# Query and key columns interleaved by head, so that one stack copy takes both halves, in a replanned step order

## Chip, cores and metric

The kernel runs on one Trainium2 chip, on 8 cores. Each core computes one of the eight batch rows (512 tokens of 256 features) with the same program; the cores exchange nothing. The time is that of the slowest core, in microseconds of device time.

## What is computed

The output is `x + linear_attention(layernorm(x)) + ffn_block(layernorm(x))`, cut here to what matters:

```python
xn = _layernorm(x)
# branch 1: 32 heads of 64
q, k, v = relu(proj(Wq)), relu(proj(Wk)), proj(Wv)
kv = einsum('bhsd,bhse->bhde', k, v)
out = einsum('bhsd,bhde->bhse', q, kv) / clip(einsum('bhsd,bhd->bhs', q, k.sum(2)), 1e-6) @ Wo + bo
# branch 2: causal softmax attention with 16 heads of 16, then 8 experts, top 2
q, k, v = (_rmsnorm(xn, w_ln1) @ W.T for W in (Wq, Wk, Wv))        # 16 heads of 16
attn = softmax(where(causal, q @ k.T / 4, -inf)); x2 = xn + (attn @ v) @ Wo.T
y = x2 + sum over the top 2 experts of share * Wd[e] @ (silu(Wg[e] @ m) * (Wu[e] @ m)),  m = _rmsnorm(x2, w_ln2)
```

## The kernel before

The program is one list of 378 steps, written out in a table (`SCHEDULE`). Each engine takes from it, in that order, the steps in which it takes part, and waits by semaphores for the step of another engine that it needs. TensorE's steps take the eight PSUM banks in turn (`ring`), so step n waits until the reader of step n-8 is done.

The steps that matter here, by their names in the table:

- `xs`, `x2T`: the normalised rows of the softmax branch and their transposition. ScalarE writes the high part `x2T_hi`, VectorE the low part `x2T_lo` (L1075). `xn`, `xT` do the same for the first branch.
- `wf`: weights of query, key and value of the softmax branch, split into `F_hi` (ScalarE, L869) and `F_lo` (VectorE, L1034).
- `qf`, `kf` with a number 0 or 1: queries and keys, transposed, 128 of the 256 columns at a time. Each is a TensorE step of 6 matmuls of 512 columns (L632) and is split into three bf16 parts in the tile `qk_parts`: ScalarE writes the first, VectorE the second (L1079, L1080), GpSimd or VectorE the third (L551, L1083).
- Stack copies (L421): the scores are one matmul with the parts stacked along the contraction, 6 x 16 rows. SyncE copies the parts from `qk_parts` into `qstack` and `kstack`, 6 copies for each of `qf` 0, `qf` 1, `kf` 0, `kf` 1. The kernel before has heads 0 to 7 in columns 0 to 127 and heads 8 to 15 in the others, and scores of heads 0 to 7 wait for the first half's 12 copies alone.
- `sa`, `sb`, `sc`: masked scores (L658, L669). VectorE takes their maxima (L1037, 56 reductions in all). `mp` splits the maxima of 8 heads in three parts (L1161 to L1165), `mx` transposes them on TensorE (L766), and three small DMAs bring them into `qstack`.
- `za`, `zb`, `zc`: the scores again, transposed and less the maxima (L663). ScalarE takes two exponentials of each, GpSimd or VectorE makes a low part, and `AV` (L796) multiplies with the values.
- `k`, `g`, `kv`, `q`, `o`, `oT`, `y`: the first branch in 8 chunks. `W` is the split of a chunk's weight, whose loads into `raw_a` SyncE issues (L388), and `wv` the same for the values; `xh` prepares `x_ones`, which `g` reads.
- `rank`, `scatter`, `jT`, `G`, `U`, `hT`, `dn`, `put`, `ew`: the experts. `scatter` (L598) is eight indirect DMAs, `ew` loads the 1.5 MB of one expert's weights (L410, L607), 23 times.

SyncE goes through the same table: at `qf` and `kf` it issues stack copies, at `W` and `wv` the next load of that weight, so a copy whose data is late holds up what stands behind it on that queue.

Of the kernel before, what the change touches and what calls it, by code (L numbers as in the profile page):

```python
# [33 lines left out]
CH = 8  # L34
# [42 lines left out]
    ln ln ln1 ln1 xs xs wv xs xs wf wf x2T x2T W xn wf xn xn xn kf qf/dve W/dve xT xT vf xh kf W/dve qf k q vf k q sa  # L77
    sb sc sb sb sb sc sc sa W W sb g sb W sa sa sa xr sa sa sb sb kv sa xb sc mp k k wv o xr o W o o q sb mx W W g sa
    sa sa sa zb/pool zb/pool sb sb sa zc/pool sc za/pool sc sa za/pool zc/pool sb za/pool sb q sa sa sc xr zb/pool
    za/pool sb sb sb sc mp zb/pool k kv oT mx wv/dve AV oT za/pool za/pool ew k fill zb zb/pool AV zb/pool za zc/pool  # L80
    o o zc g za/pool o o zb/pool AV za/pool zb oT za/pool oT kv wv/dve zb zc AV zc/pool zb/pool zb y za k za AV
    zb/pool zc/pool k za/pool za/pool AV za zb/pool ew za/pool zc/pool zb zb ew xr g ew y W W W AV AV ew q foT foT q
    yf yf rms xm W o o o k k o mT ew mT kv logits wv/dve W top g W rank q q W/dve oT oT scatter scatter scatter o o o
    o q scatter scatter scatter k scatter k scatter oT oT kv wv g y y W jT q W W G U o jT jT W/dve hT o o o places dn
    ew G U W/dve ew G U hT put jT jT oT hT dn dn ew put ew ew G U put oT kv jT k ew k q q W/dve hT g G U wv/dve dn jT
    hT put o o ew o o k k kv dn ew G ew U oT q q wv/dve put g hT ew G U res dn jT jT hT ew o ew oT o o o q dn G U ew
# [5 lines left out]
def all_steps():  # L92
# [6 lines left out]
        "wf": [("wf", n) for n in range(3)],  # L99
# [70 lines left out]
def program(nc, x, wa, wf, we, wr, w_ln1, w_ln2, bo, out, x_places, rows_store):  # L170
    with ExitStack() as ctx:
# [1166 lines left out]
```

## Time and profile before

| | |
|---|---|
| times of three runs | 280.67, 282.07, 294.97 us (median 282.07) |
| profiled execution, its own time | 280.87 us |
| span of its slowest core (core 3) | 279.1 us |
| spans of all cores | 267.9 to 279.1 us |
| TensorE busy, core 3 | 252.4 us (90%) |
| VectorE, ScalarE, GpSimd busy | 150.4, 126.1, 116.3 us |
| moved by DMA | 58.32 MB |

The span runs from the first to the last instruction of a core; 1.8 us of the execution lie outside it. A number of the table is an average over stages: in each of them something else may be the last to arrive. All views are of core 3 unless another core is named.

### The profile page before, as it was taken

What the parts mean: (1) busy time and instruction counts of PE and PEld (TensorE: products, weight loads), DVE (VectorE), ACT (ScalarE), POOL (GpSimd) and SP (SyncE); (2) the same over time, 40 slices, a digit from 0 to 9 for tenths busy, and PEclk for the clock granted to TensorE, in tenths of its full rate; (3) what the DMA queues carried; (4) which work ended last, traced back from release to release, by engine and by line L of the source; (5) the groups of instructions that cost most, each with busy time, mean ns of one, the idle gap of its engine ahead of it and who ended that gap; (6) DMA issues with size and microseconds to landing.
All of it is one profiled execution on the core that took longest, in us unless ns stands there. A gap on an engine that the chain in (4) does not pass through costs nothing.

```text
span 279.1 us, 5245 instructions; the slowest of 8 cores (267.9 to 279.1 us)
## 1 busy us (share of the span) xinstructions
PE 252.4 (90%) x2037; PEld 197.0 (71%) x2037; DVE 150.4 (54%) x383; ACT 126.1 (45%) x240; POOL 116.3 (42%) x139
## 2 busy tenths in 40 slices
PE   0599899998999999999099999999999999899956
PEld 0389689787989899999098635695866765663645
DVE  4768899897889663997022533232530520122164
ACT  2865324895999974662022333243232321142310
POOL 7748763893663870316421312501370222036110
PEclk9999999999999999999659999999999999999999
DMA  5999983303957589465260588998899899986043
GB/s 140 257 95 239 235 205 96 80 2 73 308 138 196 183 363 280 152 227 189 84 132 0 152 242 327 327 312 328 198 340 346 276 313 322 360 312 271 5 148 104
DMA packets 22007, 58.32 MB, mean 209 GB/s; under 512 B 4336, under 2 KB 13808, under 8 KB 19040
## 3 DMA queue, kind: packets, MB, share of 16 engines
q1 hardware_dynamic: 17872, 31.26, 41.2%
q0 software_dynamic: 3104, 26.17, 27.1%
q10 hardware_dynamic: 1008, 0.58, 0.7%
q8 instruction: 16, 0.26, 0.4%
q14 instruction: 7, 0.06, 0.1%
HBM read 50.10 MB, written 4.69 MB: 196 GB/s over the span
## 4 chain that ended last, share of the span: by engine, by line
PE 63%; DMA 15%; DVE 13%; issue 4%; ACT 1%; SPq 1%; POOL 1%; DVEq 0%
PE ring L632 24%; PE ring L841 11%; DMA qk_parts<-we,weight_row 11%; PE ring L637 7%; PE ring L856 6%; DVE minus_max L1037 4%; PE ring L796 3%; DMA qstack<-qk_parts 2%; PE ring L663 2%; PE ring L642 2%; PE ring L658 2%; PE ring L669 2%; PE ring L848 1%; SPq L421 1%; DVE o L1128 1%
## 5 line engine op out<-in xcount | busy, mean ns | idle before, releaser
L869 ACT ACTIVATE exps_vf<-ring 128x512 f16<-128x512 f32 (+2 forms) x108 | 57.6, 702 | 29.7 <-PE ring L841 15.1
L591 POOL TENSOR_TENSOR exps_vf<-exps_vf 128x512 f16<-128x512 f32 x28 | 32.1, 1173 | 14.9 <-ACT exps_vf L869 14.7
L585 POOL TENSOR_TENSOR Wa_lo<-raw_a,Wa_hi 128x512 fp32r<-128x512 f32 x17 | 21.6, 1282 | 39.6 <-ACT Wa_hi L869 39.6
L1280 DVE TENSOR_TENSOR exps_vf<-ring,exps_vf 128x512 f32<-128x512 f32 (+1 forms) x12 | 8.3, 691 | 52.4 <-PE ring L841 48.0
L1037 DVE TENSOR_REDUCE minus_max<-ring 128x1 f32<-128x512 f32 (+3 forms) x56 | 25.3, 527 | 1.8 <-PE ring L669 1.8
L632 PE MATMUL ring<-k_hi,x_ones_hi 128*128 128x256 f32 x64 | 19.8, 309 | 6.4 <-DVE k_lo L1094 6.4
L616 POOL DMA_INDIRECT rows_store<-kstack,number_of x12 | 11.7, 976 | 30.8 <-ACT kstack L869 28.8
L869 ACT ACTIVATE Wa_hi<-raw_a 128x512 fp32r<-128x512 f32 x24 | 14.7, 650 | 12.4 <-PE ring L632 5.5
L632 PE MATMUL ring<-k_lo,x_ones_hi 128*128 128x256 f32 x64 | 19.1, 299 | 0.0
L632 PE MATMUL ring<-k_hi,x_ones_lo 128*128 128x256 f32 x64 | 19.1, 299 | 0.0
L632 PE MATMUL ring<-Wa_hi,xT_hi 128*128 128x256 f32 x64 | 18.7, 293 | 0.0
L869 ACT ACTIVATE kstack<-ring,share_of 128x256 f32<-128x256 f32 (+1 forms) x12 | 5.7, 474 | 28.6 <-PE ring L856 19.8
L869 ACT ACTIVATE k_hi<-ring 128x512 fp32r<-128x512 f32 x16 | 9.6, 614 | 19.5 <-PE ring L632 12.1
L632 PE MATMUL ring<-Wa_lo,xT_hi 128*128 128x256 f32 x64 | 18.1, 282 | 0.0
L632 PE MATMUL ring<-Wa_hi,xT_lo 128*128 128x256 f32 x64 | 18.1, 282 | 0.0
L632 PEld LDWEIGHTS ring<-k_hi,x_ones_hi 128*128 128x128 f32 x64 | 13.3, 207 | 6.7 <-issue 6.5
L637 PE MATMUL ring<-kv,q 128*128 128x130 f32 x128 | 16.9, 278 | 0.0
L1094 DVE SCALAR_TENSOR_TENSOR k_lo<-ring,k_hi 128x512 fp32r<-128x512 f32 x16 | 10.7, 684 | 11.3 <-issue 7.5
L637 PEld LDWEIGHTS ring<-kv,q 128*128 128x128 f32 x128 | 15.5, 191 | 1.5 <-issue 1.2
L841 PE MATMUL ring<-spare,exps_vf 128*64 128x512 f32 x32 | 14.5, 596 | 1.7 <-DMA qk_parts<-we,weight_row 1.0
L869 ACT ACTIVATE q<-ring 128x512 f32<-128x512 f32 x16 | 9.7, 606 | 13.3 <-PE ring L632 13.3
L841 PE MATMUL ring<-qk_parts,exps_vf 128*64 128x512 f32 x32 | 14.6, 599 | 0.0
(237 smaller groups left out, 729.0 us busy)
## 6 DMA issues: line engine op xcount, KB each, us to landing
raw_a<-wa SPq DMA_DIRECT2D x32, 256.0 KB
spare<-we SPq DMA_DIRECT2D x2, 1536.0 KB, 8.7
qk_parts<-we SPq DMA_DIRECT2D x2, 1536.0 KB
exps_vf<-we SPq DMA_DIRECT2D x2, 1536.0 KB, 7.9
x_places<-empty_row SPq DMA_DIRECT2D x1, 1560.0 KB, 14.3
kstack<-qk_parts SPq DMA_DIRECT2D x12, 128.0 KB, 7.1
qstack<-qk_parts SPq DMA_DIRECT2D x12, 128.0 KB, 6.5
qstack<-we SPq DMA_DIRECT2D x1, 1536.0 KB, 6.3
```

What stands on the lines that cost most here:

```text
L585: last = nc.gpsimd.tensor_tensor(Wa[1][:, c % 2, j, :], raw_a[:, j, :], Wa[0][:, c % 2, j, :].bitcast(F32), ALU.subtract)
L591: last = nc.gpsimd.tensor_tensor(lo, ex[:, Z_AT[s] % ER, :], hi, ALU.subtract)
L616: pool.indirect_dma_start(out=rows_store, out_offset=bass.IndirectOffsetOnAxis(ap=number_of[rows, j:j + 1], axis=0), in_=yb[rows, j % YR], ...
L632: last = nc.tensor.matmul(to, left(a, c), right(b, c), start=n == 0, stop=n == len(pairs) - 1)
L637: last = nc.tensor.matmul(to, left(c), right(c), start=c == 0, stop=c == blocks - 1)
L796: last = nc.tensor.matmul(to[:, at:at + FV], pT[a][:, p % 2, left:left + P], vf[:, kb, 2 * p + n, :, :], start=kb == 0 and a == 0, stop=kb ...
L841: last = nc.tensor.matmul(to[half, :], jT[:, u % JR, c, half], expert_weight(j, n, DC)[:, c, :], start=c == 0, stop=c == DC - 1)
L856: last = nc.tensor.matmul(to[half, 0:D], hT[:, u % 2, i * P + a * BT:i * P + (a + 1) * BT], expert_weight(j, 2, IC)[:, i, :], start=i == 0 ...
L869: return nc.scalar.activation(to, src, func, **kw)
L1037: return nc.vector.tensor_reduce(to, src, AX.X, ALU.max, negate=True)
L1094: last = nc.vector.scalar_tensor_tensor(k[1][:, at, :], src.rearrange("p (t n) -> p t n", t=2), 0.0, k[0][:, at, :].bitcast(F32), ALU.max, ...
L1280: last = nc.vector.tensor_tensor(hidden[rows, j % 2, :], src[rows, :], hidden[rows, j % 2, :], ALU.mult)
```

## The change

The weight columns of query and key are laid out on the host so that columns 0 to 127 hold the even heads and columns 128 to 255 the odd ones. The two halves of `qk_parts` stand side by side, so the 16 rows of a part go to the stack in one copy: 12 copies of 256 KB with rows of 2 KB in place of 24 of 128 KB with rows of 1 KB. All heads now wait for all 12. The weight of the keys is loaded ahead of that of the queries, a TensorE step that reads `x2T` waits for the two halves of it one by one, five early loads move behind the query copies, and the table of steps is a new one.

```diff
@@ SCHEDULE (all lines differ; the first)
-    ln ln ln1 ln1 xs xs wv xs xs wf wf x2T x2T W xn wf xn xn xn kf qf/dve W/dve xT xT vf xh kf W/dve qf k q vf k q sa
+    ln ln ln1 ln1 xs xs xs xs wf x2T x2T wf W/dve xn xn xn xn wf kf kf xT xT qf wv/dve xh qf xr xr vf W k k W/dve vf
@@
-        "wf": [("wf", n) for n in range(3)],
+        "wf": [("wf", n) for n in (1, 0, 2)],
@@
+LAST_SPLIT = [s for s in ORDER if s[0] in ("qf", "kf")][-1]
@@
-        fqk = qk_parts[:].bitcast(BF16).rearrange("p (n b a s) -> p n b a s", n=2, b=2, a=PARTS)
+        fqk = qk_parts[:].bitcast(BF16).rearrange("p (n a b s) -> p n a b s", n=2, a=PARTS, b=2)
@@
-            def stack_qk(n, b):
-                s = ("kf" if n else "qf", b)
+            def stack_qk(n):
+                kind = "kf" if n else "qf"
                 sp.wait_ge(ones_set, FH // 2)
-                heads = slice(b * GH, (b + 1) * GH)
                 for a, g in sorted((a, g) for g, a in enumerate((Q_PARTS, K_PARTS)[n])):
-                    w.on(("act", "dve", LOW[s])[a], s)
-                    to = (qstack, kstack)[n][g:STACK:6, heads, :]
-                    sp.dma_start(to, fqk[:, n, b, a, :]).then_inc(stacks_in[b], 16)
+                    for b in range(2):
+                        w.on(("act", "dve", LOW[(kind, b)])[a], (kind, b))
+                    sp.dma_start((qstack, kstack)[n][g:STACK:6], fqk[:, n, a]).then_inc(stacks_in, 16)
@@
-            load_piece(0, 2)
-            sp.dma_start(wf_o[:], wf[3]).then_inc(wf_in[3], 16)
-            sp.dma_start(bias[:], bo.partition_broadcast(P)).then_inc(bias_in, 16)
-            sp.dma_start(w2[:], w_ln2.partition_broadcast(P)).then_inc(w2_in, 16)
-            sp.dma_start(raw_r[:], wr).then_inc(r_in, 16)
+            def later_loads():
+                load_piece(0, 2)
+                sp.dma_start(bias[:], bo.partition_broadcast(P)).then_inc(bias_in, 16)
+                sp.dma_start(wf_o[:], wf[3]).then_inc(wf_in[3], 16)
+                sp.dma_start(w2[:], w_ln2.partition_broadcast(P)).then_inc(w2_in, 16)
+                sp.dma_start(raw_r[:], wr).then_inc(r_in, 16)
@@
-                if kind == "qf":
-                    stack_qk(0, s[1])
-                elif kind == "kf":
-                    stack_qk(1, s[1])
+                if s == ("qf", 1):
+                    stack_qk(0)
+                elif s == ("kf", 1):
+                    stack_qk(1)
...
+                if s == LAST_SPLIT:
+                    later_loads()
@@ products(), called for qf, kf and vf with halves_of="x2T"
+                    if halves_of:
+                        w.on("dve", (halves_of, c))
@@
-                    w.on("dve", ("x2T", 1))
                     w.on("dve", ("wf", n))
@@
-                    pe.wait_ge(stacks_in[h // GH], STACKED)
+                    pe.wait_ge(stacks_in, STACKED)
@@ by_heads(), on the host
-        halves = m.reshape(D, 2, GH, FD).transpose(0, 1, 3, 2).reshape(D, D)
+        halves = m.reshape(D, GH, 2, FD).transpose(0, 2, 3, 1).reshape(D, D)
```

VectorE's program at the start of the softmax branch, from the rows on `xs` on. Before:

```order
L1068 TENSOR_SCALAR xn<-x_rows,moments,scales 128x256 x2
L1034 TENSOR_TENSOR F_lo<-exps_vf,F_hi 128x512 x2
L1075 SCALAR_TENSOR_TENSOR x2T_lo<-ring,w,x2T_hi 128x512 x2
L1034 TENSOR_TENSOR F_lo<-exps_vf,F_hi 128x512
L1079 SCALAR_TENSOR_TENSOR exps_vf<-ring,qk_parts 128x512
```

The same place of the changed kernel:

```order
L1071 TENSOR_SCALAR xn<-x_rows,moments,scales 128x256 x2
L1037 TENSOR_TENSOR F_lo<-exps_vf,F_hi 128x512
L1078 SCALAR_TENSOR_TENSOR x2T_lo<-ring,w,x2T_hi 128x512 x2
L1037 TENSOR_TENSOR F_lo<-exps_vf,F_hi 128x512
L1037 TENSOR_TENSOR Wa_lo<-raw_a,Wa_hi 128x512
```

One of the two weight splits moved from ahead of `x2T_lo` to behind it.

SyncE's queue from the load of the second and third weight pieces to the last stack copy. Before:

```order
L388 DMA raw_a<-wa 128x512 x2
L432 DMA wf_o<-wf 128x512
L433 DMA bias<-bo 128x256
L434 DMA w<-w_ln 128x256
L435 DMA raw_r<-wr 128x16
L394 DMA raw_a<-wa 128x512
L395 DMA last_row<-wa 128x256
L388 DMA raw_a<-wa 128x512
L421 DMA kstack<-qk_parts 16x8x512 x6
L421 DMA qstack<-qk_parts 16x8x512 x6
L388 DMA raw_a<-wa 128x512
L421 DMA kstack<-qk_parts 16x8x512 x6
```

(one load and six more `qstack` copies follow). The same queue of the changed kernel:

```order
L389 DMA raw_a<-wa 128x512 x2
L420 DMA kstack<-qk_parts 16x8x1024 x6
L395 DMA raw_a<-wa 128x512
L396 DMA last_row<-wa 128x256
L420 DMA qstack<-qk_parts 16x8x1024 x6
L389 DMA raw_a<-wa 128x512
L433 DMA bias<-bo 128x256
L434 DMA wf_o<-wf 128x512
L435 DMA w<-w_ln 128x256
L436 DMA raw_r<-wr 128x16
```

The copies are twelve, the value loads (which wait for the step `wv`) stand between those of the keys and those of the queries, and the five early loads stand behind them.

VectorE's program around the first scores, from the last steps ahead of them to the second `mp`. Before:

```order
L1094 SCALAR_TENSOR_TENSOR k_lo<-ring,k_hi 128x512
L1037 TENSOR_REDUCE minus_max<-ring 128x1 x3
L1037 TENSOR_REDUCE minus_max<-ring 128x2
L1037 TENSOR_REDUCE minus_max<-ring 128x1 x6
L1037 TENSOR_REDUCE minus_max<-ring 128x2 x2
L1037 TENSOR_REDUCE minus_max<-ring 128x1 x14
L1116 COPY kv<-ring 64x2x65 x2
...
L1094 SCALAR_TENSOR_TENSOR k_lo<-ring,k_hi 128x512 x2
...
L1164 CAST m_parts<-bias 128x32
```

The changed kernel:

```order
L1097 SCALAR_TENSOR_TENSOR k_lo<-ring,k_hi 128x512 x2
L1119 COPY kv<-ring 64x2x65 x2
L1040 TENSOR_REDUCE minus_max<-ring 128x1 x12
L1040 TENSOR_REDUCE minus_max<-ring 128x2 x2
L1040 TENSOR_REDUCE minus_max<-ring 128x1 x8
...
L1097 SCALAR_TENSOR_TENSOR k_lo<-ring,k_hi 128x512
L1040 TENSOR_REDUCE minus_max<-ring 128x1 x11
L1164 CAST m_parts<-minus_max 128x32
```

The two `k_lo` of the second chunk and the copy of `kv` stand ahead of the first maximum now, and one `k_lo` of the third chunk ahead of the second `mp`.

## Rows read from the trace of the kernel before

**Rows 1.** Spans of the cores: span, mean granted TensorE clock.

```profile
core 2: 276.6 us, clock 0.981
core 3: 279.1 us, clock 0.981
...
core 7: 267.9 us, clock 1.000
```

**Rows 2.** Waits of TensorE: line, awaited instruction, us in total, times, longest.

```profile
PE ring L632 <- DVE k_lo L1094: 6.4, 1, 6.4
PE ring L632 <- DVE x2T_lo L1075: 1.8, 1, 1.8
...
PE ring L766 <- DVE m_parts L1165: 1.3, 1, 1.3
PE ring L658 <- DMA qstack<-qk_parts: 1.2, 1, 1.2
```

**Rows 3.** Waits of TensorE for the stack copies, cores 2 and 6.

```profile
PE ring L658 <- DMA qstack<-qk_parts: 3.5, 1, 3.5
...
PE ring L658 <- DMA qstack<-qk_parts: 3.0, 1, 3.0
```

**Rows 4.** Core 2 after that wait: PE, PEld, DVE, ACT, POOL busy, PEclk, DMA.

```profile
32.00:36.00 4.00, 3.99 (x21) 2.65 (x22) 3.47 (x9) 1.15 (x2) 2.13 (x2) 0.57 1.11 204
```

**Rows 5.** TensorE of core 2 in order of time: the second `mx`.

```profile
67.65 0.23 PE L766 MATMUL ring<-ident,m_parts 128*96 128x128 bf16 x1 [1.22 <-DVE m_parts L1165]
```

**Rows 6.** ScalarE and VectorE in order of time at the start: start, duration.

```profile
8.97 1.14 ACT L869 ACTIVATE F_hi<-exps_vf 128x512 fp32r<-128x512 f32 x2
10.01 1.24 ACT L869 ACTIVATE x2T_hi<-ring,w 128x512 fp32r<-128x512 f32 x2
9.62 1.29 DVE L1034 TENSOR_TENSOR F_lo<-exps_vf,F_hi 128x512 fp32r<-128x512 f32 x2 [1.03 <-ACT F_hi L869]
10.83 1.40 DVE L1075 SCALAR_TENSOR_TENSOR x2T_lo<-ring,w,x2T_hi 128x512 fp32r<-128x512 f32 x2
```

**Rows 7.** TensorE in order of time: matmuls of 512 columns, two early, two later.

```profile
12.88 0.63 PE L632 MATMUL ring<-x2T_lo,F_hi 128*128 128x512 f32 x1
13.31 0.63 PE L632 MATMUL ring<-x2T_hi,F_lo 128*128 128x512 f32 x1
...
16.36 0.40 PE L632 MATMUL ring<-x2T_lo,F_hi 128*128 128x512 f32 x1
16.59 0.39 PE L632 MATMUL ring<-x2T_hi,F_lo 128*128 128x512 f32 x1
```

**Rows 8.** Stretches, columns as in Rows 4; the last two are DMA share and GB/s.

```profile
8.00:10.00 2.00, 1.59 (x7) 1.35 (x8) 0.97 (x3) 2.00 (x4) 1.35 (x3) 1.00 0.97 268
18.00:20.00 2.00, 2.00 (x15) 1.87 (x15) 1.93 (x4) 1.78 (x5) 0.29 (x1) 1.00 0.79 26
26.00:28.00 2.00, 2.00 (x17) 1.95 (x16) 1.97 (x3) 1.65 (x2) 1.93 (x2) 1.00 1.12 234
80.00:90.00 10.00, 10.00 (x151) 9.18 (x151) 8.95 (x17) 9.98 (x22) 4.21 (x4) 1.00 0.50 120
```

**Rows 9.** SyncE's stack issues: ns min/median/max, first and last start.

```profile
L421 SPq DMA_DIRECT2D kstack<-qk_parts x12: 547/582/681, 16.1 to 28.0; - x12
L421 SPq DMA_DIRECT2D qstack<-qk_parts x12: 547/583/820, 20.0 to 33.3; - x12
```

**Rows 10.** DMA issues: number, KB each, median us to landing.

```profile
kstack<-qk_parts SPq DMA_DIRECT2D x12, 128.0 KB, 7.1
```

**Rows 11.** VectorE in order of time: the first maxima, the second `mp`.

```profile
30.81 11.37 DVE L1037 TENSOR_REDUCE minus_max<-ring 128x1 f32<-128x512 f32 x26 [0.80 <-PE ring L669]
...
64.00 0.19 DVE L1165 TENSOR_TENSOR m_parts<-bias,m_parts 128x32 bf16<-128x32 f32 x1
```

**Rows 12.** ScalarE in order of time, during the scatters.

```profile
138.10 0.60 ACT L869 ACTIVATE k_hi<-ring 128x512 fp32r<-128x512 f32 x1 [7.35 <-remote]
```

**Rows 13.** GpSimd in order of time: the low part of `x_ones`.

```profile
23.96 2.39 POOL L568 TENSOR_TENSOR x_ones_lo<-fo,x_ones_hi 128x1020 fp32r<-128x1020 f32 x1
```

More of the change, by code:

```diff
@@ L76 @@
 SCHEDULE = """
-    ln ln ln1 ln1 xs xs wv xs xs wf wf x2T x2T W xn wf xn xn xn kf qf/dve W/dve xT xT vf xh kf W/dve qf k q vf k q sa
[L78 to L86, printed above, removed]
@@ new lines @@
+    zb/pool sb sb sa sb mp oT za/pool oT zc/pool k kv mx wv/dve AV zb zb za/pool zc/pool za g AV zb zb/pool za/pool
+    ew fill o o AV za zc/pool ew zc k o o zb kv zb/pool za/pool wv za AV zc/pool oT oT za/pool za/pool k AV zb zb zc
+    za za/pool y zb/pool zb/pool AV zb/pool za za zc/pool zb ew y g AV AV foT q foT ew q ew W W yf yf rms xm ew o o o
+    o k k mT mT kv W W W wv logits top g rank q q res scatter W/dve oT oT o o scatter o o k k kv scatter scatter
+    scatter scatter scatter oT oT q g scatter q wv y y W jT o W/dve o W G U jT W/dve o hT jT o places dn ew ew put G
@@ L330, in program @@
         xj_in, put = [sem(f"xj_in{n}") for n in range(XR)], [sem(f"put{n}") for n in range(YR)]
-        stacks_in, m_in = [sem(f"stacks_in{b}") for b in range(2)], [sem(f"m_in{b}") for b in range(2)]
+        stacks_in, m_in = sem("stacks_in"), [sem(f"m_in{b}") for b in range(2)]
         tile_summed, tile_added = sem("tile_summed"), sem("tile_added")
@@ L401, in load_expert @@
                 elif j in (0, 1):
-                    for b in range(2):
-                        sp.wait_ge(stacks_in[b], STACKED)
+                    sp.wait_ge(stacks_in, STACKED)
                     sp.wait_ge(m_in[1], 16 * PARTS)
@@ L549, in _ @@
                     w.on("dve", s)
-                    middle, low = (fqk[:, int(kind == "kf"), s[1], a, :] for a in (1, 2))
+                    middle, low = (fqk[:, int(kind == "kf"), a, s[1], :] for a in (1, 2))
                     last = nc.gpsimd.tensor_tensor(low, rest_f[s], middle, ALU.subtract)
@@ L907, in step @@
                 elif kind in ("qf", "kf"):
-                    last = copy(fqk[:, int(kind == "kf"), s[1], 0, :], src, scale=FD ** -0.5 if kind == "qf" else 1.0)
+                    last = copy(fqk[:, int(kind == "kf"), 0, s[1], :], src, scale=FD ** -0.5 if kind == "qf" else 1.0)
                 elif kind == "vf":
@@ L1077, in step @@
                 elif kind in ("qf", "kf"):
-                    p = [fqk[:, int(kind == "kf"), s[1], a, :] for a in range(PARTS)]
+                    p = [fqk[:, int(kind == "kf"), a, s[1], :] for a in range(PARTS)]
                     link(nc.vector.scalar_tensor_tensor(rest_f[s], src, FD ** -0.5 if kind == "qf" else 1.0, p[0], ALU.mult, ALU.subtract))
```

21 lines of the change are left out of this document (12 added, 9 removed).

## The prediction

> **What bounds the kernel now.** I read the spans of the cores first: they run from 267.9 us to 279.1 us, so the time is made by the worst of eight and not by a typical one [rows 1]. Core 7 has nearly no waits. Core 3, the slowest, is 11.2 us longer. Its waits of TensorE show why: 6.4 us in one piece, while ScalarE stood still for 7.35 us in the middle of the scatters, on something outside the core's engines that the profile calls remote [rows 2, 12]. The change has no part in that. Next come the waits that lie where the change is: 1.8 us for `x2T_lo` before the first `kf`, 1.2 us for the stack copies, 1.3 us for `m_parts` before the second `mx` [rows 2]. On cores 2 and 6 the stack wait is 3.5 and 3.0 us [rows 3], and behind it the granted clock of core 2 is 0.57 for 4 us, which is near the lower of its levels, 1.2 instead of 2.4 GHz: its matmuls take about twice as long there, so some 1.7 us more are lost [rows 4, 7]. Between the waits TensorE's matmuls stand back to back, so what counts is how much TensorE work is done by when, and which other engine stops it. From the first score to the second `mp` that is VectorE: 26 maxima take 11.37 us, and the stretch from 30.81 to 64.19 us holds 56 of them [rows 11].
>
> **The change, part by part.**
>
> *The start.* Before, ScalarE splits two weights (1.14 us from 8.97) and then makes `x2T_hi`; VectorE splits two (1.29 us, from 9.62) and then makes the two `x2T_lo`, 10.83 to 12.23; TensorE begins at 12.29 [rows 6]. With one split ahead, `x2T_lo` begins about 0.6 us sooner, at 10.2, and since `kf` 0 now waits for the first half only, TensorE starts when that is written, 0.7 us later: 10.95. The three matmuls on the first half last 3 x 0.43 = 1.3 us [rows 7], to 12.25, and the second half should be there by 11.8. Gain 1.3 us; bounds 0.6 (only the split counts) and 1.8 (the whole wait). The host layout, the sum of the products and the number of all instructions but the DMAs are as before, and cost nothing.
>
> *TensorE up to the first score.* Ahead of it now stand 4 `kf`/`qf` steps of 6 matmuls, and `vf`, `k` of chunk 0 and `k` of chunk 1, six steps worth 6 matmuls of 512 columns each, then `g` (worth 12.4) and `kv`. That is 24 + 36 + 12.4 = 72.4 matmuls at the later pace of 0.23 us [rows 7] = 16.7 us, with 1.8 us for the transpositions `xT` and the small matmuls of `kv`, both of which I take at about 0.9 us, and about 1.8 us for some nine matmuls at the slow pace at the start (9 x 0.2): 20.3 us, so the first score could start at 31.3. Before it starts at 30.3 on core 3 with 3.8 us less work done (`g` and `kv` of chunk 0 come after it there).
>
> *Are the stacks there by then?* The copies are half as many, and an issue takes about 0.65 us from one to the next (the first six `kstack` copies fill the time from 16.1 to the first `qstack` copy at 20.0) [rows 9]. The key copies begin when both `kf` are split, about 16 us, and end near 20. Then SyncE waits for `wv`, which VectorE does after `qf` 0, about 20.5, so the query copies are issued from 21.3. Their last needs GpSimd's low part of `qf` 1, which stands behind `x_ones_lo`, 2.39 us [rows 13]: 19.8 + 1.2 + 2.4 + 1.2 = 24.6, issued by 25.2. What the queue carries from 16 us is 3.15 MB of copies and 0.39 MB of values. At the 234 GB/s of the time when the old copies flowed [rows 8] that is 15.1 us, the end at about 31.5 with a start at 16.4; at the 268 GB/s that loads in 2 KB rows reached it is 13.2 us, the end at 29.6. There is another gain: before, in 18 to 20 us, DMA engines were busy for 0.79 and moved 26 GB/s [rows 8], with the early small and broadcast loads in the queue, and these now stand behind the copies. I take 30.0, between the two and nearer the faster, as the rows are 2 KB now; the wait is then 0, with bounds 0 and 1.5 us. So 1.2 us go on core 3 and 3.5 on core 2, with its slow clock.
>
> For rows inside SBUF the Trainium skill (DMA: Bandwidth & Descriptors, section "Why small descriptors are slow (HBM only)") says that SBUF to SBUF transfers don't suffer from small descriptors. By that rule the longer rows bring nothing and the end stays near 31.5, within 0.2 us of the first score. The trace has only mixed stretches, 234 GB/s with copies and 268 without, so it doesn't settle it.
>
> *VectorE from the first score to the second `mx`.* Its work there loses two `k_lo` and a copy of `kv`, gains one `k_lo` and loses a wait of 1.0 us that one `g` between two scores caused: with 0.65 us for a `k_lo` and 0.6 for the copy, 33.4 - 0.6 - 0.65 - 1.0 = 31.2 us. From 31.8 (the first score plus its 0.45 us) the second `mp` ends at 63.0 to 63.3. TensorE needed 64.3 - 30.3 - 1.3 = 32.7 us for this stretch before; without `g` and `kv` (3.8) and with what it takes on (1.9, below) it is 30.8, so it would be there at 62.1. It waits about 1 us again, and the second `mx` runs at 63.4 instead of 64.3 on core 3. But one more `k` step (1.4 us) and half an `oT` (0.5) are done by then. The gain at this point is thus 0.9 + 1.9 = 2.8 us on core 3. It is less than the 1.3 + 1.2 + 1.3 of the three waits because VectorE takes over as the last. On core 2, where the second `mx` comes at 67.65 [rows 5], it is 6 us.
>
> *Later.* The steps done by the last `AV` are the same in both tables, and so is the rest. In 80 to 90 us ScalarE is busy for 9.98 of 10 [rows 8], so it could hold back a faster TensorE. The new table puts ScalarE's second `oT` copy and second `k` copy of this stretch ahead of the second `mx`, where before they lay behind it: some 1.2 us less for it to do, at about 0.6 each. So I cost it at 0, with bounds 0 and 1.5. The later loads of `bias`, `wf_o`, `w2` and the third piece are used long after they land (GpSimd's `xb` may wait for `bias` some us, and the first that needs it is the first `mp`, behind 28 maxima). In the expert part the order of `dn` and of the `ew` behind it changes by a few us each way; `G` steps follow the `dn` that frees their buffer by at least as much TensorE work as the tightest does now. 0, bounds -1 and +1.5. The scatters are as before, with one GpSimd addition (`res`) ahead of them instead of later, while it waits for `rank`.
>
> **Sum.** Core 3: 279.1 - 2.8 = 276.3; with the 1.8 us outside the span 278.1, against the profiled execution's own 280.87. Two of the three runs lie close on its two sides, 280.67 and 282.07, so I do not shift it: **278.2 us**.
>
> **The rivals.**
>
> *A. The worst core changes.* If the 7 us stop in the scatters is rare and the time is usually made by the cores that wait for the stacks, the gain is theirs: core 2 goes from 276.6 to about 270.6, and the slowest to 272 to 274, time 272 to 276. For it: these waits and the clock behind them stand on several cores at once. Against it: without the stop, the profiled execution would have been 278.4.
>
> *B. The gain is used up later,* by ScalarE in 66 to 100 us or by the experts' weights, whose loads run close to the DMA engines' limit: 280 to 282.5. For it: ScalarE's 9.98 of 10. Against it: core 7 has the same ScalarE work and ends 8.7 us before core 2 [rows 1], so neither holds it at core 2's pace.
>
> *C. The stacks come late, slower than before.* All 16 heads now hang on the last of 12 copies, behind `wv` on SyncE and `x_ones_lo` on GpSimd, where before 8 heads hung on half of them. If `x_ones_lo` or `wv` slips by 2 us and the landing takes 8 us on a crowded die, a little over the median of 7.1 [rows 10], the last is in at 35.5: a wait of 4 us, 1.7 us for the clock. The change loses from a landing at about 34 on, where the wait eats the 2.8 us; at 35.5 the time is 284, at 39 over 288.
>
> *D. The longer rows do nothing* for the rate (the rule above): 278.4 at most, inside the forecast.
>
> **Chances.** Forecast, 276.5 to 280: 0.50 (D is in it). A: 0.26. B: 0.15. C: 0.09, half of it over 2%. The range 272 to 283.5 leaves out the tail of A and most of C's. About 2% is what a measurement of this kernel can tell from no change: faster means below 276.4, which is A, 0.27; slower above 287.7, 0.05; between, 0.68.
>
> **What the new profile would show.** TensorE's first `kf` at 11 us instead of 12.3; no wait for a stack copy, or under 1 us, on all cores, and no lowered clock behind it; first score at 31 to 32 us; the second `mx` at 63 to 64 on all cores, behind a wait of about 1 us for `m_parts`; a stop of ScalarE of several us in the scatters on some core. Wrong would be: a first score after 34, or a lead of 2 to 3 us at the second `mx` that is gone by the last `AV` near 99.5.

## The result, and the profile after

The changed kernel takes 293.67 us (median of four runs, 290.04 to 308.0), the kernel before in the same session 287.77 us (280.67 to 294.97). In some executions of either kernel one die shows a lower granted clock and the time is some per cent longer; the ratios leave these out, and where a profiled execution was such, its end of TensorE is marked * below and is not to be read. The ratio is 1.036, 95% interval 1.0185 to 1.054: **slower**, as the whole interval lies above 1, while its lower end does not show a full 2%. Forecast had been 278.2 us and no worse than 283.5. The profiled execution took 290.04 us.

The spans of the cores come first, as in [rows 1]: core, span, mean granted clock.

```profile
core 0: 288.0 us, clock 0.970
core 1: 278.6 us, clock 0.993
core 2: 279.5 us, clock 0.982
core 3: 288.3 us, clock 0.974
...
core 7: 278.4 us, clock 0.994
```

The fastest core needs 278.4 us; before, only core 3 needed more than that, 279.1 [rows 1]. So this is no matter of one bad core. What TensorE of core 3 waited for (the answer to [rows 2]; us in total, times, longest):

```profile
PE ring L637 <- DVE k_lo L1097: 6.0, 2, 4.8
PE ring L824 <- DVE marks L1223: 3.1, 1, 3.1
...
PE ring L769 <- DVE m_parts L1168: 2.1, 1, 2.1
...
PE ring L663 <- DMA qstack<-qk_parts: 1.5, 1, 1.5
...
PE ring L637 <- DVE x2T_lo L1078: 0.8, 1, 0.8
```

And on core 0, the answer to [rows 3]:

```profile
PE ring L663 <- DMA qstack<-qk_parts: 4.3, 1, 4.3
PE ring L824 <- DVE marks L1223: 3.1, 1, 3.1
```

Two rows are news: the stack wait is there on all cores (1.5 to 4.3 us), and a wait of 3.1 us for `marks`, which the kernel before did not have, is there on all eight. To place them I cut TensorE's timeline of every core at the same marks, since the time itself is the maximum over eight cores with stops of several us that come and go. Medians over the cores, us:

| | before | after |
|---|---|---|
| first `kf` | 11.9 | 11.2 |
| first score | 30.5 | 35.4 |
| first score to second `mx` | 34.0 | 34.2 |
| second `mx` to last `AV` | 38.1 | 37.5 |
| last `AV` to `rank` | 18.6 | 21.7 |
| `rank` to first `G` | 22.9 | 23.7 |
| first `G` to last `dn` | 111.4 | 112.7 |
| last `dn` to the end of TensorE | 13.3 | 12.5 |
| end of TensorE | 271.4 | 278.8 |

The loss stands in two places: 4.9 us at the first score and 3.1 us ahead of `rank`. (Medians of parts do not add up exactly.) The first varies between executions: in two later runs whose program is the same up to the first scores it was 6.6 and 6.5 us.

**The first place.** SyncE's issues of the copies on core 3, as in [rows 9]:

```profile
L420 SPq DMA_DIRECT2D kstack<-qk_parts x6: 547/604/680, 16.0 to 19.4; - x6
L420 SPq DMA_DIRECT2D qstack<-qk_parts x6: 548/586/695, 22.3 to 25.6; - x6
```

and the DMA in stretches (columns of [rows 4]; the last two are DMA share and GB/s):

```profile
16.00:18.00 2.00, 2.00 (x11) 1.68 (x10) 1.97 (x4) 1.33 (x3) 1.64 (x2) 1.00 0.29 72
18.00:20.00 2.00, 2.00 (x15) 1.84 (x15) 1.97 (x6) 2.00 (x5) 0.91 (x2) 1.00 1.05 308
...
22.00:24.00 2.00, 2.00 (x19) 2.00 (x19) 2.00 (x2) 1.16 (x3) 1.64 (x2) 1.00 1.07 236
...
30.00:32.00 2.00, 2.00 (x19) 2.00 (x19) 0.69 (x1) 0.77 (x2) 0.37 (x1) 1.00 1.08 233
```

The engines are full from 18 us on and move 213 to 308 GB/s in each stretch of 2 us, 213 to 253 in five of the seven up to 32 us. The last query copy was issued at 25.6 and took 8.4 us to land. TensorE was not ready early either:

```profile
25.81 0.35 PE L637 MATMUL ring<-k_hi,x_ones_hi 128*128 128x256 f32 x1 [1.18 <-DVE k_lo L1097]
34.15 0.38 PE L663 MATMUL ring<-kstack,qstack 96*128 96x384 bf16 x2 [1.46 <-DMA qstack<-qk_parts]
```

Without the 1.46 us it would have begun its first score at 32.7. On the median core that point is 33.3: of the 4.9 us, 2.8 are TensorE's own work ahead of the scores and 2.1 the wait for the stacks.

What the wait costs does not end with it. On core 0, behind 4.3 us of it, the granted clock falls to 0.50 (1.2 GHz), and again behind the wait for `marks`:

```profile
36.00:38.00 2.00, 0.44 (x3) 0.30 (x4) 0.00 (x0) 0.00 (x0) 0.00 (x0) 0.50 1.08 354
38.00:40.00 2.00, 2.00 (x11) 1.14 (x9) 1.60 (x5) 0.00 (x0) 1.69 (x1) 0.50 0.44 152
132.00:134.00 2.00, 1.91 (x15) 1.62 (x16) 1.52 (x11) 1.90 (x4) 0.00 (x0) 0.50 0.22 66
```

Cores 1, 4 and 5 have the first of these too, behind waits of 2.4, 2.6 and 1.8 us. These four need 34.9 to 35.7 us from the first score to the second `mx`, the other four 33.3 to 33.5. In the kernel before, three cores had it (35.6 against 34.0). So the new order is 0.5 to 0.8 us shorter there at full clock, which the median of 34.2 hides. And on core 0, one of the two slowest, `rank` to the first `G` takes 27.1 us, where four cores without the second fall take 23.2.

**The second place.** VectorE and GpSimd of core 3 in order of time, start and duration, ahead of `rank`:

```profile
119.49 3.76 POOL L588 TENSOR_TENSOR Wa_lo<-raw_a,Wa_hi 128x512 fp32r<-128x512 f32 x3 [5.98 <-ACT Wa_hi L872]
...
122.42 0.87 DVE L1217 CAST top_f<-top_at 128x32 f32<-128x32 uint32 x1
123.21 1.41 POOL L583 TENSOR_TENSOR wv<-raw_a,last_row 128x256 f32<-128x256 f32 x2
123.32 1.35 DVE L1219 TENSOR_TENSOR chosen<-experts,top_f 128x32 f32<-128x32 f32 x2
124.58 2.34 POOL L625 TENSOR_TENSOR acc<-acc,xn 128x1024 f32<-128x1024 f32 x1
124.70 2.23 DVE L1222 TENSOR_TENSOR gap<-top 128x4 f32<-128x4 f32 x1
126.86 0.18 DVE L1223 TENSOR_TENSOR marks<-chosen 128x32 bf16<-128x32 f32 x1
```

and the same steps of the kernel before:

```profile
119.55 0.18 DVE L1214 CAST top_f<-top_at 128x32 f32<-128x32 uint32 x1
119.77 0.29 DVE L1216 TENSOR_TENSOR chosen<-experts,top_f 128x32 f32<-128x32 f32 x2
120.10 0.17 DVE L1219 TENSOR_TENSOR gap<-top 128x4 f32<-128x4 f32 x1
```

`gap` handles four numbers per row. It took 0.17 us before and 2.23 now, and it ends when GpSimd's `res` (L625) ends: 124.70 + 2.23 = 126.93, 124.58 + 2.34 = 126.92. `top_f` ends with the weight splits (123.29 and 123.25) and `chosen` with `wv` (124.67 and 124.62). The three grow by 0.69, 1.06 and 2.06 us, 3.8 in all, and the wait for `marks` is 3.1 us.

The Trainium skill (SBUF — State Buffer, section "Who interferes with whom") says that a VectorE operation with two inputs in SBUF contends with a GpSimd instruction that reads SBUF for one pair of ports, a lock held for the whole instruction, and it names casts among those with one input that can contend too. The three ends above agree, that of the cast `top_f` with them.

### The profile page after: what moved, and what is told of

It reads as the page before. It is cut to its first block, busy times and chain, and to the rows that moved or that the text cites. A ratio compares the mean times of both kernels' runs of the same rounds, so it can differ in the third digit from the quotient of the medians.

```text
span 288.3 us, 5238 instructions; the slowest of 8 cores (278.4 to 288.3 us)
## 1 busy us (share of the span) xinstructions
PE 256.4 (89%) x2037; PEld 198.5 (69%) x2037; DVE 152.4 (53%) x382; ACT 126.3 (44%) x240; POOL 115.6 (40%) x140
## 4 chain that ended last, share of the span: by engine, by line
PE 58%; DMA 17%; DVE 13%; ACT 5%; issue 3%; another core or an unknown queue 2%; POOL 2%; SPq 0%; ACTq 0%; DVEq 0%
PE ring L637 24%; PE ring L844 10%; DMA exps_vf<-we,weight_row 7%; PE ring L642 6%; PE ring L859 6%; DMA rows_store<-kstack,number_of 4%; DMA qstack<-qk_parts 3%; PE ring L668 3%; PE ring L799 2%; ACT exps_vf L872 2%; PE ring L647 2%; DVE minus_max L1040 2%; PE ring L674 2%; PE ring L663 1%
## 5 line engine op out<-in xcount | busy, mean ns | idle before, releaser
L872 ACT ACTIVATE exps_vf<-ring 128x512 f16<-128x512 f32 (+3 forms) x108 | 57.5, 708 | 33.0 <-PE ring L844 20.9
L594 POOL TENSOR_TENSOR exps_vf<-exps_vf 128x512 f16<-128x512 f32 x25 | 28.8, 1180 | 16.9 <-ACT exps_vf L872 16.9
L588 POOL TENSOR_TENSOR Wa_lo<-raw_a,Wa_hi 128x512 fp32r<-128x512 f32 x16 | 20.6, 1304 | 37.1 <-ACT Wa_hi L872 36.9
L1040 DVE TENSOR_REDUCE minus_max<-ring 128x1 f32<-128x384 f32 (+3 forms) x56 | 25.5, 530 | 1.3 <-PE ring L674 1.3
L1172 DVE TENSOR_TENSOR exps_vf<-exps_vf 128x512 f16<-128x512 f32 x15 | 11.6, 792 | 8.1 <-ACT exps_vf L872 8.1
L844 PE MATMUL ring<-exps_vf 128*64 128x512 f32 x56 | 14.7, 594 | 1.4 <-DMA exps_vf<-we,weight_row 1.4
```

The source lines that it names most:

```text
L588: last = nc.gpsimd.tensor_tensor(Wa[1][:, c % 2, j, :], raw_a[:, j, :], Wa[0][:, c % 2, j, :].bitcast(F32), ALU.subtract)
L594: last = nc.gpsimd.tensor_tensor(lo, ex[:, Z_AT[s] % ER, :], hi, ALU.subtract)
L844: last = nc.tensor.matmul(to[half, :], jT[:, u % JR, c, half], expert_weight(j, n, DC)[:, c, :], start=c == 0, stop=c == DC - 1)
L872: return nc.scalar.activation(to, src, func, **kw)
L1040: return nc.vector.tensor_reduce(to, src, AX.X, ALU.max, negate=True)
L1172: last = nc.vector.tensor_tensor(lo, ex[:, Z_AT[s] % ER, :], hi, ALU.subtract)
```

## Experiments

All are cut at the same marks; medians over the eight cores, us. "Before" on their chips had medians of 281.70 (first four runs), 282.78 (next four), 278.99 (next three) and 293.05 (the last, from 279.83 to 309.9 and so of little use). A ratio stands where one could be formed.

| kernel | first score | to second `mx` | last `AV` to `rank` | end of TensorE | time, ratio to before |
|---|---|---|---|---|---|
| before | 30.5 | 34.0 | 18.6 | 271.4 | |
| after | 35.4 | 34.2 | 21.7 | 278.8 | 293.67, 1.036 |
| `res` and `wv` away | 37.1 | 35.5 | 20.5 | 283.1 | 293.94 |
| before, `res` and `wv` early | 31.5 | 34.0 | 18.6 | 275.4 | 283.88, 1.011 |
| before, 12 copies | 40.8 | 37.7 | 18.6 | 285.9* | 297.18 |
| after, 24 copies | 33.3 | 38.1 | 21.7 | 281.6 | 294.63 |
| before, start part | 30.8 | 34.1 | 18.6 | 270.5 | 281.83 |
| after, queries sooner | 33.3 | 34.3 | 21.7 | 279.9 | 290.76, 1.029 |
| before, five loads later | 29.0 | 38.1 | 18.6 | 275.6* | 290.48 |
| after, splits as before | 37.0 | 35.8 | 18.5 | 280.2 | 294.64, 1.026 |
| after, both repairs | 32.8 | 34.2 | 18.5 | 280.6* | 282.04, 1.009 |
| before, start part and four loads | 29.1 | 34.5 | 18.6 | 270.0 | 279.62, 0.9975 |
| both repairs, `g` behind scores | 33.5 | 42.1 | 18.5 | 280.2 | 290.72, 1.044 |
| both repairs, loads after landing | 33.2 | 37.9 | 18.5 | 277.2 | 288.16 |

In the run with both repairs TensorE of cores 0 to 3 ended at 272.9 to 277.0, where a median of 274 to 275 had been expected.

**The whole layout alone, and the layout undone.** Edits: the kernel before with the twelve copies and nothing else; the changed kernel with

```diff
-                pe.wait_ge(stacks_in, STACKED)
+                pe.wait_ge(stacks_in[h // GH], STACKED)
-                sp.dma_start((qstack, kstack)[n][g:STACK:6], fqk[:, n, a]).then_inc(stacks_in, 16)
+                sp.dma_start(to, fqk[:, n, b, a, :]).then_inc(stacks_in[b], 16)
```

> The kernel before with the layout and the 12 copies of 256 KB alone; table, loads and x2T waits as before. Theory G (gate): what makes the first score late is that all heads hang on the last copy, whose parts VectorE and GpSimd finish at 28 to 29.5 us here: first score at 34 to 36 us on all cores instead of 29.3 to 32.0, second `mx` 3 to 4 us later, time +3 to +5 us. Rival R (rate): rows of 2 KB and half the issues make up for it: first score at 31.5 or earlier, time within 1 us.

> The changed kernel with the old layout: 24 copies of 128 KB, scores of heads 0 to 7 wait for the first half only; the new table, the moved loads and the x2T waits stay. Theory G: the first score hangs on the queries' first half, whose copies SyncE can issue only behind 12 key copies (0.65 us each from 16 us, so to 24 us) and the value loads: issued 24.8 to 28.7, landed by 32 to 34; first score 33 to 34.5 us, somewhat earlier than the 34.1 to 37.6 of the changed kernel, time -1 to -2 us against it. Rival R: with 12 more issues and rows of 1 KB the stacks come later still, first score at 36 or more.

With twelve copies in the old order, TensorE of core 3 shows:

```profile
41.04 0.59 PE L656 MATMUL ring<-kstack,qstack 96*128 96x512 bf16 x1 [10.70 <-DMA qstack<-qk_parts]
```

The wait is 10.0 to 13.1 us on the eight cores; the query copies were issued from 30.69 us, when the second half of the queries was ready. So the single gate is a real cost, twice what was expected of it (40.8 for 34 to 36), and the new table hides some 5 us of the 10.

With 24 copies in the new order the first score comes at 33.3 on the median core, without a stack wait on any. That is the very time at which TensorE was ready in the changed kernel, so the gate of twelve copies costs 2.1 us there and the work moved ahead of the scores the other 2.8. The end of TensorE did not gain, but not because of the second half's copies: these landed by 33.8 to 36.8 us and no core waited for them. It is the five later loads that came late, from 33 us on behind 24 issues. On core 3:

```profile
42.54 1.15 ACT L874 ACTIVATE Wa_hi<-raw_a 128x512 fp32r<-128x512 f32 x2 [5.50 <-DMA raw_a<-wa]
44.22 0.39 PE L639 MATMUL ring<-k_hi,x_ones_hi 128*128 128x256 f32 x1 [2.98 <-ACT q L874]
```

ScalarE's `q` stands behind those weight splits. Seven cores have such a wait of TensorE, 2.0 to 3.0 us, and need 37.4 to 39.1 us from the first score to the second `mx`; core 5 has none and needs 34.9. The run with the five loads later (38.1) and the one with the loads after the landing (37.9), below, show the same.

**The start alone.** Edit, on the kernel before: key weights first, one split behind `x2T`, halves one by one.

```diff
-    ln ln ln1 ln1 xs xs wv xs xs wf wf x2T x2T W xn wf xn xn xn kf
+    ln ln ln1 ln1 xs xs wv xs xs wf x2T x2T wf W xn wf xn xn xn kf
```

> The kernel before with one edit: the key weights are loaded and split first, the split of the query weights stands behind `x2T`, and the steps on `x2T` wait for its two halves one by one. Layout, 24 copies and all later steps stay as before. Theory G (the loss comes from the wait of all heads for twelve late copies): the first `kf` on TensorE comes 0.9 to 1.3 us earlier than in the kernel before on every core, the first score 0.3 to 1.3 us earlier, and from there all stretches are as before; time 0 to 1.3 us under the kernel before, so no difference that can be told at this noise. Rival (the early start crowds the DMA queues and costs what it gains): the first score at 30.3 to 31.4 us as before or later.

The first `kf` comes at 11.1 instead of 11.9, but the first score at 30.8 against 30.5. The rival holds in its result: TensorE arrives sooner and waits for `qstack` instead, 0.8 to 4.7 us on seven cores (3.00 on core 3, against 1.2 before). The copies, not TensorE, set the first score on most cores of the kernel before as well (five of eight wait there).

**The query copies issued sooner.** Edit: `xh` and the first `wv` moved behind the second `qf`.

```diff
-    ... qf wv/dve xh qf xr xr vf W k k
+    ... qf qf wv/dve xh xr xr vf W k k
```

> The changed kernel with the steps `xh` (GpSimd's `x_ones_lo`, 2.4 us) and the first `wv` moved behind the second half of the queries, so that on GpSimd, VectorE and SyncE nothing stands between the key copies and the query copies. Theory Q (the copies come late because of what stands ahead of their issue): the query copies are issued from about 20 us instead of 22.3, the last lands at 31.5 to 33 instead of 33.3 to 37, and the first score is at 32.5 to 33.5 us on the median core instead of 35.3. Rival R (the DMA engines are full from 18 to 35 us, and the bytes set the end): the issue is earlier, the landing takes longer by the same amount, and the first score stays within 0.7 us of that of the changed kernel. Time under Q 1.5 to 2.5 us below the changed kernel.

They were issued from 20.6 us on core 3, and the first score came at 33.3 instead of 35.4, with a stack wait on four cores only. Core 3 and its landings (least, median, longest):

```profile
32.51 0.38 PE L663 MATMUL ring<-kstack,qstack 96*128 96x384 bf16 x2
...
DMA to landing us min/median/max: 5.9/6.9/7.9
```

Theory Q holds: 2.1 us, or 3.7 against the two other executions with the order of the changed kernel. The value loads (0.39 MB) that stood between key and query copies now stand behind them.

**`g` behind the scores,** to see the landing unhidden.

```diff
-    W/dve vf xr g k k kv xb sb sb sb sa sa sb sb wv q W
+    W/dve vf xr k k xb sb sb sb sa sa g sb sb kv wv q W
```

> The changed kernel with both repairs and with `g` and `kv` of chunk 0 back behind the first scores, as in the kernel before. TensorE is then ready for the first score at about 29 us, so the first score shows when the twelve copies have landed, not hidden by other work. The prediction said 30.0; the runs so far say 31.5 to 33.5. If it is TensorE's own work ahead that made the first score late in the run with the query copies sooner (no wait on four cores there), the first score is now up to 3 us earlier, at 30 to 31. If the copies hold it, it stays at 31.5 to 33.5 behind a wait of 2.5 to 4 us for `qstack`, and the slow clock may follow.

TensorE of core 3, and its DMA and clock around the wait:

```profile
33.72 0.58 PE L663 MATMUL ring<-kstack,qstack 96*128 96x384 bf16 x2 [4.51 <-DMA qstack<-qk_parts]
```

```profile
16.00:18.00 2.00, 2.00 (x14) 1.78 (x13) 1.35 (x3) 1.56 (x3) 1.32 (x2) 1.00 0.01 3
...
32.00:34.00 2.00, 0.28 (x2) 0.14 (x3) 0.00 (x0) 0.00 (x0) 0.00 (x0) 0.65 1.08 348
34.00:36.00 2.00, 2.00 (x11) 1.13 (x9) 0.00 (x0) 0.00 (x0) 1.53 (x1) 0.50 1.01 364
```

The copies are in at 32.8 to 34.3 us on the eight cores, behind waits of 4.0 to 4.8 us, and the granted clock is 0.50 after that (1.2 GHz). The copies hold the first score, as the second case of the expectation said. The stretch behind it is 8 us longer, and that is the edit's own doing: `k_hi` of chunk 1 is written into the buffer that `g` of chunk 0 reads, VectorE's `k_lo` waited 14.61 us for it, and the first maxima stand behind `k_lo` in VectorE's order. With `g` ahead of the scores, as in the run with both repairs, TensorE is ready at 31.9 to 33.8 us and six of eight cores have no stack wait, so there the work ahead holds it as much as the copies do.

**Loads only after the copies have landed.**

```diff
             def later_loads():
+                sp.wait_ge(stacks_in, STACKED)
```

> The changed kernel with both repairs and one more edit: SyncE waits until all twelve stack copies have landed before it issues the five later loads (in the changed kernel and in the run with both repairs they are issued from 26 us on, while the query copies are in flight). Theory B (the loads share the DMA engines with the copies and make them late by the loads' own bytes, some 0.8 MB or 3 us at 230 to 250 GB/s): the copies land by 30.5 to 31.5 us, no core waits for `qstack`, and the first score is at 31.9 to 32.8 us on all cores, set by TensorE's own work. Rival (the twelve copies alone fill the time): landing at 33 as in the run with `g` behind the scores, first scores at 32 to 35 as with both repairs. The loads then come at 32 to 38 us, and ScalarE may wait for the third weight piece or GpSimd for `bias`, 1 to 4 us, so that the first `mx` may be later than 15.2 us behind the first score. Time 0.5% either way of the run with both repairs, 1 to 2% over the kernel before.

On core 3 the DMA engines are full from 18 to 30 us and then free:

```profile
18.00:20.00 2.00, 2.00 (x12) 1.72 (x11) 1.65 (x4) 0.87 (x2) 0.74 (x1) 1.00 1.02 302
...
28.00:30.00 2.00, 2.00 (x19) 2.00 (x18) 0.00 (x0) 0.71 (x2) 1.92 (x3) 1.00 1.04 228
30.00:32.00 2.00, 2.00 (x19) 2.00 (x19) 0.69 (x1) 0.89 (x2) 0.95 (x1) 1.00 0.41 82
```

The seven stretches from 18 to 32 us move 302, 259, 230, 223, 231, 228 and 82 GB/s, 3.11 MB in all, which is the twelve copies (3.15 MB) and nothing else. They were in by 31.8 on core 3, when SyncE went on, and by 34.4 on the last core (last issue plus longest landing); the first score stayed at 33.2 and five cores still waited 1.2 to 1.6 us. The rival holds: the loads were not what made the copies late. The five loads then came late themselves (on core 3 a wait of GpSimd of 4.83 us for `bias`, and of ScalarE of 3.7 us for a weight), and the second `mx` with them.

**The router's place: GpSimd's work as before.** Edit: the three splits and `wv` of this stretch where the old table has them, `res` behind the expert steps.

```diff
-    xm ew o o o o k k mT mT kv W W W wv logits top g rank q q res scatter
+    xm W ew o o o o k k mT mT kv W logits wv/dve top g W rank q q scatter
```

> The changed kernel with GpSimd's work around the router's logits as in the kernel before: the three weight splits one by one among the output steps, behind `logits` and behind `g`, the fifth `wv` on VectorE behind `logits`, and `res` behind the expert steps. Theory P (VectorE's copies and additions between tiles in SBUF are drawn out while GpSimd works on tiles in SBUF): the stretch from the last `AV` to `rank` is 18.6 to 19.2 us on all cores as before, instead of 21.7, and the wait for `marks` of 3.1 us is gone. Rival (the longer stretch comes from the order of TensorE's steps in the new table): 21 to 21.7 us as in the changed kernel. The first score stays at 34 to 37.6 us. Time 2 to 3 us below the changed kernel under P.

```profile
125.44 0.18 DVE L1217 CAST top_f<-top_at 128x32 f32<-128x32 uint32 x1
125.65 0.30 DVE L1219 TENSOR_TENSOR chosen<-experts,top_f 128x32 f32<-128x32 f32 x2
125.98 0.17 DVE L1222 TENSOR_TENSOR gap<-top 128x4 f32<-128x4 f32 x1
```

The stretch is 18.5 us on all eight cores, against 21.7 on all eight: 3.2 us, and that GpSimd's work beside the chain made the loss is shown; that the two share ports is the reading that fits the ends. The first score was at 37.0 in this execution, and the ratio, 1.026 (1.0168 to 1.0357), can't be told from the 1.036 of the changed kernel.

A half of it had been tried first, `res` and `wv` alone (`wv` on VectorE ahead of the logits), with the splits left where they were:

> The changed kernel, with the GpSimd addition `res` put back to where the kernel before has it (behind the step `U` 6) and the chunk-4 value weights `wv` made by VectorE again. Theory P (shared port): GpSimd's `wv` and `res` run beside VectorE's short operations between `logits` and `marks` and stretch them, so they cost TensorE its new 3.1 us wait ahead of `rank`. Then the stretch from the last `AV` to `rank` goes from 21.7 back to about 18.6 us on all cores, the wait for `marks` vanishes, and the time falls by 3 us (ratio to the kernel before about 1.025). Rival Q (order of VectorE): the wait comes from VectorE's own queue ahead of `logits` (two `k_lo`, `kv`); then the stretch stays at 21.7 or falls by under 1 us, as that queue is the same.

It gave 20.5, only 1.2 us back, as VectorE's `wv` now ran into the splits: 2.68 us for the two of its operations that take 0.75 alone.

```profile
119.65 3.96 POOL L588 TENSOR_TENSOR Wa_lo<-raw_a,Wa_hi 128x512 fp32r<-128x512 f32 x3 [5.98 <-ACT Wa_hi L872]
...
121.22 2.68 DVE L1109 TENSOR_TENSOR wv<-raw_a,last_row 128x256 f32<-128x256 f32 x2
```

The counterpart put `wv` and `res` of the kernel before early on GpSimd:

> The kernel before, with these two alone as in the changed one: `wv` of chunk 4 on GpSimd, behind the last weight split ahead of `rank`, and `res` between that and the first scatter. Theory P: the stretch from the last `AV` to `rank` grows from 18.6 us to between 20 and 21.7, and the time by 1.5 to 3 us. Rival Q: it stays at 18.6, since VectorE's queue has one step less.

The stretch to `rank` stayed at 18.6, but `rank` to the first `G` grew from 22.9 to 26.7: there they met the small operations that work out the places for the scatters. The ratio is 1.011 (1.0003 to 1.0213).

```profile
126.89 2.34 POOL L622 TENSOR_TENSOR acc<-acc,xn 128x1024 f32<-128x1024 f32 x1
126.97 2.31 DVE L1253 TENSOR_TENSOR bias<-bias 128x32 f32<-128x32 f32 x1
```

In the kernel before that addition took 0.19 us.

**Both repairs together** (the two diffs above):

> The changed kernel with both repairs, that of the query copies (`xh` and the first `wv` behind the second half of the queries) and that of the router (GpSimd's splits as before). Theory: the two losses are independent and add up, so first score at 32 to 34.5 us, last `AV` to `rank` 18.5 us on all cores, and the last instruction of TensorE on the median core some 4.5 to 5 us earlier than in the changed kernel (278.8), at 274 to 275; the kernel before has 271.4 there. What is left of the loss is the first score, 2 us later than before, because the twelve copies and the work moved ahead of the scores hold it. Time 285 to 287 us. Rival (the loss lies in many small things of the new order): the median end stays over 277.

The ratio to the kernel before falls from 1.036 to 1.009 (1.0055 to 1.0121). The time is 282.04 us where the kernel before had 278.99. Both places came back in one kernel, as two independent losses do; what is left stands at the first score, 2.3 us late.

**The early loads, by themselves.** Edit, on the kernel before: the five loads behind the last stack copy.

> The kernel before with one edit: the five early loads (third weight piece, `wf_o`, `bias`, `w2`, the router's weights) stand behind the last stack copy on SyncE. If these loads hold up the copies (0.8 MB of them by broadcast or small rows), the waits for `qstack` of 1.2 us on core 3 and 3.5 us on core 2 are shorter by 1 to 2 us and the first scores come at 29.5 to 30.5 on all cores. If they do not, the first scores stay at 29.3 to 32.0. In both cases the third piece or `bias` may come late instead: then a wait for `raw_a` or for `bias` on the engine that reads them, 1 to 4 us, and the second `mp` later. Time within 2 us of the kernel before.

The first score comes at 29.0 with no stack wait on any core (7.1 us to landing become 3.7 on core 3, and the median over the cores 6.5 becomes 4.6), but ScalarE then waits for the third weight piece:

```profile
38.31 0.63 ACT L874 ACTIVATE Wa_hi<-raw_a 128x512 fp32r<-128x512 f32 x1 [7.86 <-DMA raw_a<-wa]
```

and the second `mx` is later than before. So four of them were moved and the third piece left early, together with the start part:

> The kernel before (24 copies, scores of 8 heads gated by their half, old order) with the start part and with four of the five later loads (`bias`, `wf_o`, `w2`, the router's weights) behind the last stack copy; the third weight piece stays early. If the small and broadcast loads held up the copies, the first score comes at 28 to 29.5 us on all cores with no wait for `qstack`, and the wait for `raw_a` that followed in the run with all five is absent, so that the second `mx` comes at 62 to 63.5 us and the median end of TensorE near 269.5; time 0.5 to 1% under the kernel before. If it was the third piece (256 KB) that held them up, the first scores stay at 29 to 32.

```profile
L422 SPq DMA_DIRECT2D kstack<-qk_parts x12: 552/583/680, 15.6 to 28.0; - x12
...
DMA to landing us min/median/max: 3.1/3.5/4.2
```

The same 128 KB key copies that took 7.1 us to land [rows 10] take 3.5 on core 3 when `bias`, `wf_o`, `w2` and the router's weights are not in the queue ahead of them. Over the cores the median goes from 6.5 to 3.9, with 5.6 for the start part alone; three cores stay at 5.3 to 5.7. First score at 27.6 to 29.7 on all cores, end of TensorE 1.4 us sooner. The time is 0.9975 of the kernel before (0.994 to 1.0011): the best of all, and not told apart from it.

## Why the prediction was wrong

Its own sign of being wrong, a first score after 34, is met on all cores (34.1 to 37.6). Step by step:

- *The start* was right in size: `kf` at 10.64 on core 3, against 10.95 forecast. That it would reach the end was wrong: the run with the start alone shows it spent in front of the stacks.
- *"TensorE up to the first score", 31.3.* It was ready at 32.7 on core 3: a wait of 1.18 us for `k_lo` was missing from the sum.
- *"Are the stacks there by then? I take 30.0", bounds 0 and 1.5 us of wait.* This is **the first step that failed**. The queries' issue came 1 us later than forecast (22.3 to 26.2, for 21.3 to 25.2), and the copies fill the engines from 18.0 us, not 16.4. In the run with the loads after the landing the six full stretches from 18 to 30 us move 246 GB/s in the mean, so the twelve need 12.8 us by themselves, to 30.8, and TensorE was let go about 1 us later. With the value loads in between, 3.54 MB / 246 GB/s = 14.4 us, it is 32.4 and 33.4. The last copy landed at 34.0 on core 3 and at up to 37.4 on core 0; each first score stood behind a stack wait, 1.46 us on core 3, 2.1 on the median core and 4.3 at most, where 0 was forecast and 1.5 the bound. What spreads the landing over the cores by 3 us stays open. The lowered clock behind the wait, which was to vanish, is there on four cores. I had also put a gain on the early loads moved away; it exists in the kernel before (7.1 to 3.5 us to landing on core 3), but the twelve copies had no such backlog ahead to lose: 4.3 us for the keys, then 5.0 to 8.4 for the queries, queued behind each other.
- *The longer rows* brought 246 GB/s in the mean against the 234 of [rows 8], not 268, and the mean owes that to its first two stretches; the other four move 223 to 231. The Trainium skill (DMA: Bandwidth & Descriptors, section "Why small descriptors are slow (HBM only)") exempts transfers inside SBUF from the price of small rows, and the trace agrees. What the smaller number of copies does change is the issue. With 24 copies in the new order the engines of core 3 were busy for 0.73 to 0.75 in 20 to 26 us and moved 202 to 211 GB/s, which is 131 KB per issue of 0.62 us.
- *VectorE from the first score, 31.2 us.* It took 32.6 on core 3 (34.67 to 67.28), 0.8 us less than before and not 2.2: 0.45 us of waits between scores were left, and the second `mp` took 2.3 us in its first two operations, beside GpSimd's low parts, where 1.5 had been needed before:

```profile
57.81 8.98 POOL L594 TENSOR_TENSOR exps_vf<-exps_vf 128x512 f16<-128x512 f32 x8
...
64.48 1.24 DVE L1164 CAST m_parts<-minus_max 128x32 bf16<-128x32 f32 x1
65.76 1.08 DVE L1166 TENSOR_TENSOR bias<-minus_max,m_parts 128x32 f32<-128x32 f32 x1
```

  VectorE was the last, as predicted, so each us that the first score is late is a us at the second `mx`, and the `g` and `kv` done ahead of it buy nothing. TensorE waited 2.0 to 2.3 us for `m_parts` there, not 1.
- *"Later", costed at 0 with bounds 0 and 1.5.* One `k` step and the `oT` work done ahead of the second `mx` were to shorten the stretch from there to the last `AV` by 1.9 us. It is 0.1 us shorter on core 3 and 0.6 on the median. On cores 2 to 5 the granted clock falls to 0.50 behind the wait for `m_parts` and they need 0.8 us more than the other four, which gain 1.0. So 0.9 of the 1.9 us is missing even at full clock, and why is open.
- *"The scatters are as before, with one GpSimd addition (`res`) ahead of them ... while it waits for `rank`."* This is **the second step that failed**. Costed at 0; 3.1 us on every core, more than the stack wait cost core 3. GpSimd's idle time looked free, but VectorE's chain to `marks` ran beside it. None of the bounds had it.
- *Rival C* was the right mechanism (stacks late, then slower; 0.09): waits of 1.5 to 4.3 us, landing 34 to 37.5. Its 1.7 us for the clock fits the 1.4 to 2.4 us on the four cores that had it. Its price of 284 was low as it left out the second place. *A* did not occur: no core gained. *B* did in part: between the second `mx` and the last `AV` the credit was gone on core 3. *D*'s rule held, though not its time.

The sum again, on core 3, the slowest of both profiled executions, measured less forecast: + 2.9 (first score, 34.15 for 31.3; 1.5 of it the stacks, 1.2 `k_lo`) + 1.2 (to the second `mx`) + 1.8 (to the last `AV`) + 3.1 (to `rank`) + 0.5 (to `G`) + 2.4 (`G` to the last `dn`) = 11.9, where the span is 288.3 and 276.3 had been forecast for it. (With the 1.8 us outside the span that forecast is 278.1, not 278.2.) On the median core against the kernel before: + 4.9 + 0.2 - 0.6 + 3.1 + 0.8 + 1.3 - 0.8 = 8.9, where the end is 7.4 later. From `rank` to `G` the new table has two `o` steps more (at least 23.2 us, 22.3 before). The stretch from `G` to the last `dn` is 110.3 to 113.2 us on the cores of the kernel before and 110.7 to 114.3 here, and what moves it is not explained.

## What to carry to other kernels

Before one gate replaces two, work out when the *last* byte behind it lands: bytes over the rate of a stretch that carries just such copies, from the time that the engines are full of them, which was 2 us after the first issue. Price in what TensorE's clock does behind each new wait. When another engine is the last for the next 30 us, its first input is the due time for everything ahead, and work taken ahead of it costs its full length. And a step given to an idle GpSimd is not free while VectorE has a chain of small operations on tiles in SBUF: each of them can cost a whole GpSimd instruction.

## What the hardware showed that I had not expected

- VectorE operations of 0.17 to 0.29 us became 0.87 to 2.31 us beside GpSimd's additions, ending within 0.05 us of them. The maxima, which read PSUM, were not drawn out: 0.41 us each beside GpSimd's low parts (4.53 us for 11, from 59.82), 0.45 at the first scores (10.71 us for 24).
- Four small loads, issued at 6.0 to 8.3 us and landed by 17.3, still doubled the landing time of copies issued at 16 to 33 us on core 3 (7.1 against 3.5; medians of the cores 6.5 and 3.9). By what means is not shown.
- How long TensorE waited did not alone decide its clock. In the changed kernel the granted clock fell to 0.50 behind stack waits of 4.3, 2.6, 2.4 and 1.8 us (cores 0, 4, 1, 5) and stayed at 1.00 behind 3.3, 1.8, 1.7 and 1.5 us (cores 6, 7, 2, 3).
